# Flamingo block on one core: the first attention's value products joined to one block per quad, spread anew, with two places for the copied values

## The edit

In the first attention the eight products of a quad stand in one slot instead of two neighbouring ones: quads 0 to 2 go from slots 6+7, 10+11, 14+15 to slots 7, 11, 14, and quad 3 from slots 2+3 of the next step to its slot 4. The projections go from slot 1 to 2, the transposed maxima from 5 to 6, and ScalarE's copies follow (projections 1 to 3, maxima 5 to 6, last half of the values 3 to 4). On VectorE the statistics go from slot 0 to 2, the reciprocals from 0 to 4, the copied values from 10 to 9, the normalization from 13 to 12. `OS` has two places by the parity of the batch, in both attentions, with one semaphore for each place that counts both transfers out of it; so the copy of a batch waits for the transfers of the batch two before, and reciprocals and normalization wait for both transfers.

```diff
--- before.py
+++ after.py
@@ -41,7 +41,7 @@
 TOP = 1e30
 
 
-QK_OUT, MX_OUT, OS_FIRST, OS_LAST = 1, 5, 11, 3
+QK_OUT, MX_OUT, OS_FIRST, OS_LAST = 3, 6, 11, 4
 
 
 TERMS = ((0, 0), (1, 0), (2, 0), (0, 1), (1, 1), (0, 2))
@@ -91,10 +91,10 @@
         self.n0 = NB if before else 0
         if before:
             self.ldc, self.sp, self.mrow = before.ldc, before.sp, before.mrow
-            self.den, self.num, self.rT = before.den, before.num, before.rT
+            self.sent, self.rT = before.sent, before.rT
         else:
             self.ldc, self.sp, self.mrow = slots("ldc", U), slots("sp", 2), slots("mrow", 2)
-            self.den, self.num, self.rT = (one(w) for w in ("den", "num", "rT"))
+            self.sent, self.rT = slots("sent", 2), one("rT")
         if self.first:
             self.kp, self.yb = one("kp"), one("yb")
 
@@ -240,10 +240,10 @@
         if within(b4):
             w.wait_ge(A.oe, (NQ // 2) * (b4 + 1))
             w.wait_ge(A.rr, b4)
-            e.dma_start(M["dn"][:, 0:2 * H], M["OS"][1:98:32, 0:NQ, :]).then_inc(A.den, 16)
+            e.dma_start(M["dn"][:, 0:2 * H], M["OS"][b4 % 2][1:98:32, 0:NQ, :]).then_inc(A.sent[b4 % 2], 16)
             on = M["on" + A.name]
             w.wait_ge(A.pm, b4 - len(on) + 1)
-            e.dma_start(on[b4 % len(on)][:, :], M["OS"][0:P:NQ, 0:NQ, :]).then_inc(A.num, 16)
+            e.dma_start(on[b4 % len(on)][:, :], M["OS"][b4 % 2][0:P:NQ, 0:NQ, :]).then_inc(A.sent[b4 % 2], 16)
         if within(b2):
             if A.first:
                 shift_rows()
@@ -343,9 +343,8 @@
 
     def values_out(b, half):
         w.wait_ge(A.pv, NQ * b + 2 * half + 2)
-        w.wait_ge(A.den, 16 * (A.n0 + b))
-        w.wait_ge(A.num, 16 * (A.n0 + b))
-        e.activation(M["OS"][:, 2 * half:2 * half + 2, :], M["O"][:, :].rearrange("p (g t) -> p g t", g=2),
+        w.wait_ge(A.sent[b % 2], 32 * ((A.n0 + b) // 2))
+        e.activation(M["OS"][b % 2][:, 2 * half:2 * half + 2, :], M["O"][:, :].rearrange("p (g t) -> p g t", g=2),
                      ACT.Copy).then_inc(A.oe, 1)
 
     def exponentials(b, k):
@@ -539,14 +538,14 @@
             scores(t, k)
             if A.first:
 
-                if k == 1 and within(b0):
+                if k == 2 and within(b0):
                     projections(b0)
-                if k in (2, 3) and within(b4):
-                    values(b4, 3, k - 2)
-                if k == 5 and within(b2):
+                if k == 4 and within(b4):
+                    values(b4, 3, 0, 1)
+                if k == 6 and within(b2):
                     maxima(b2)
-                if k in (6, 7, 10, 11, 14, 15) and within(b3):
-                    values(b3, k // 4 - 1, k % 2)
+                if k in (7, 11, 14) and within(b3):
+                    values(b3, (7, 11, 14).index(k), 0, 1)
                 if k == 9 and within(b2):
                     context(b2)
                 if k == 12 and within(b5):
@@ -628,13 +627,13 @@
             e.tensor_tensor(part_of(S, 2), Q, part_of(S, 1), ALU.subtract).then_inc(A.res2, 1)
 
     def reciprocals(b):
-        w.wait_ge(A.den, 16 * (A.n0 + b + 1))
+        w.wait_ge(A.sent[b % 2], 32 * ((A.n0 + b) // 2 + 1))
         w.wait_ge(A.rT, 16 * (A.n0 + b))
         e.reciprocal(M["rdn"][:, 0:2 * H], M["dn"][:, 0:2 * H]).then_inc(A.rr, 1)
 
     def normalized(b):
         on = M["on" + A.name][b % len(M["on" + A.name])]
-        w.wait_ge(A.num, 16 * (A.n0 + b + 1))
+        w.wait_ge(A.sent[b % 2], 32 * ((A.n0 + b) // 2 + 1))
         w.wait_ge(A.rb, b + 1)
         e.tensor_tensor(on[:, :], M1[:, 256:512], on[:, :], ALU.mult).then_inc(A.on, 1)
 
@@ -658,13 +657,13 @@
             if A.first:
                 if b0 == 0 and k == 0:
                     first_normed()
-                if k == 0 and within(bn):
+                if k == (0 if t < 0 else 2) and within(bn):
                     statistics(bn)
                 if b0 == 0 and k in (2, 3):
                     parts(0, k - 2)
-                if k == 0 and within(b5):
+                if k == 4 and within(b5):
                     reciprocals(b5)
-                if k == 10 and within(b2):
+                if k == 9 and within(b2):
                     w.wait_ge(A.vt, b2 + 1)
                     w.wait_ge(A.pv, NQ * (b2 - 1))
                     w.wait_ge(M["w_w"], M["n_w"])
@@ -673,7 +672,7 @@
                         o = M["VA"][b2 % 2][:, a, 0:H, 0:32:NQ].rearrange("p (g c) r -> p c g r", c=4)
                         got = e.tensor_tensor(o, v(M1[:, 128 * a:128 * a + 128]), v(M["bv"][:, :]), ALU.add)
                     got.then_inc(A.va, 1)
-                if k == 13 and within(b5):
+                if k == 12 and within(b5):
                     normalized(b5)
             else:
 
@@ -2094,7 +2093,7 @@
     Cbs = sb("Cb", [P, U, T])
     M["Cb"] = [Cbs[:, n, :] for n in range(U)]
     M["Xn"], OS, M["rd"] = sb("Xn", [P, T]), sb("OS", [P, 8, T]), sb("rd", [P, T])
-    M["OS"] = OS[:, 0:4, :]
+    M["OS"] = [OS[:, 4 * n:4 * n + 4, :] for n in range(2)]
     PXs = sb("PX", [P, 4, 1024])
     M["PX"] = [PXs[:, n, :] for n in range(4)]
     M["big0"], M["big1"] = (PXs[:, 2 * n:2 * n + 2, :].rearrange("p a c -> p (a c)") for n in range(2))
```

## The program it belongs to

```python
def _L0_xattn_ref(x, c, Wq, bq, Wk, bk, Wv, bv, Wo, bo):     # 16 heads of 8 channels, T = 256
    q = einsum('oc,bct->bot', Wq, x) + bq[None, :, None]
    k = einsum('oc,bct->bot', Wk, c) + bk[None, :, None]
    v = einsum('oc,bct->bot', Wv, c) + bv[None, :, None]
    ...
    scores = einsum('bhkt,bhks->bhts', q, k) * SCALE
    p = softmax(scores, axis=-1)
    out = einsum('bhts,bhks->bhkt', p, v)
    return einsum('oc,bct->bot', Wo, out) + bo[None, :, None]
...
x = x + tanh(g_xattn[0]) * _L0_xattn_ref(_layernorm(x), ctx, ...)   # first attention
x = x + tanh(g_ffn[0]) * _L0_ffn_ref(_layernorm(x), ...)            # 32 experts
x = x + tanh(g_xattn[1]) * _L1_xattn_ref(_layernorm(x), ctx, ctx, gamma)   # 8 heads of 16
x = x + tanh(g_ffn[1]) * _L1_ffn_ref(_layernorm(x), ...)            # 8 experts
```

## Baseline

| | before |
|---|---|
| median of 3 runs | 729.23 us (725.5 to 729.38) |
| profiled execution | 726.51 us, span 724.7 us |
| TensorE busy | 648.5 us (89%) |
| VectorE busy | 514.1 us (71%) |
| ScalarE busy | 385.1 us (53%) |
| GpSimd busy | 353.8 us (49%) |

### One profiled run, no edit

The page is one execution under the profiler, slowest core; times in us unless marked ns, Lnnn a source line. Parts: engine busy times, 40 slices in busy tenths (PEclk is TensorE's granted clock), DMA queues, the critical chain, the costliest instruction groups (busy, mean ns, idle before and its releaser), DMA issues.

```text
span 724.7 us, 13953 instructions
## 1 busy us (share of the span) xinstructions
PE 648.5 (89%) x4737; PEld 349.1 (48%) x4738; DVE 514.1 (71%) x1238; ACT 385.1 (53%) x808; POOL 353.8 (49%) x409
## 2 busy tenths in 40 slices
PE   3898999999999999988853888899988999999997
PEld 1233444443433336777530434454543367777755
DVE  3797989999899389845246899899873863333336
ACT  2167888888888645345321566676743203444430
POOL 3846657566322110177277887652010036777735
PEclk9999999999999999999985899999999999999999
DMA  6945455556542292055553678775218412222228
GB/s 150 221 128 132 133 138 137 160 161 177 155 110 67 82 302 57 1 175 148 171 177 108 179 216 217 202 199 178 84 40 253 104 41 68 86 87 88 69 90 290
DMA packets 110153, 101.14 MB, mean 140 GB/s; under 512 B 26344, under 2 KB 95629, under 8 KB 109611
## 3 DMA queue, kind: packets, MB, share of 16 engines
q1 hardware_dynamic: 100259, 80.52, 39.5%
q0 software_dynamic: 8352, 18.74, 9.1%
q10 hardware_dynamic: 1472, 0.99, 0.6%
HBM read 58.49 MB, written 24.40 MB: 114 GB/s over the span
## 4 chain that ended last, share of the span: by engine, by line
PE 51%; DVE 15%; POOL 9%; issue 8%; DMA 8%; SPq 5%; ACT 1%; POOLq 0%; DVEq 0%
PE O L483 9%; PE S L438 7%; PE ST L1574 6%; POOL spare L308 4%; PE ST L446 3%; DVE mx L602 3%; PE M L1591 2%; PE S L1591 2%; DMA PX<-xn,TI 2%; PE M L525 2%; SPq L185 2%; PE M L532 2%; PE ST L1486 2%; DMA QS<-mxT 2%; SPq L173 2%
## 5 line engine op out<-in xcount | busy, mean ns | idle before, releaser
L602 DVE TENSOR_REDUCE mx<-S 128x2 f32<-128x512 f32 x384 | 246.9, 681 | 33.8 <-PE S L438 32.8
L356 ACT ACTIVATE PX<-ST 128x512 f32<-128x512 f32 x384 | 213.1, 593 | 53.4 <-PE ST L446 49.8
L438 PE MATMUL S<-QS 62*128 62x256 bf16 (+1 forms) x768 | 148.0, 293 | 21.6 <-DVE mx L602 12.1
L446 PE MATMUL ST<-QS 64*128 64x256 bf16 (+1 forms) x768 | 138.7, 278 | 6.6 <-DMA QS<-mxT 5.5
L483 PE MATMUL O<-PX,VA 128*32 128x256 f32 x1536 | 123.2, 394 | 0.0
L438 PEld LDWEIGHTS S<-QS 62*128 62x128 bf16 (+1 forms) x768 | 53.7, 98 | 126.1 <-DVE mx L602 60.3
L308 POOL DMA_INDIRECT spare<-ye,GI x64 | 68.2, 1065 | 26.8 <-issue 12.7
L446 PEld LDWEIGHTS ST<-QS 64*128 64x128 bf16 (+1 forms) x768 | 57.2, 97 | 22.9 <-DMA QS<-mxT 6.9
L1692 POOL DMA_INDIRECT PX<-xn,TI x39 | 39.7, 1019 | 52.7 <-DVE K1n L1886 37.2
L815 POOL DMA_INDIRECT PX<-xn,TI x32 | 33.2, 1038 | 53.5 <-DVE spare L1201 44.1
L1574 PE MATMUL ST<-EGU,Cb 128*128 x156 | 52.7, 460 | 0.3 <-ACT Cb L1647 0.3
(11 more groups left out here) (296 smaller groups left out, 1122.1 us busy)
## 6 DMA issues: line engine op xcount, KB each, us to landing
QS<-QKs SPq DMA_DIRECT2D x93, 128.0 KB
QS<-keys SPq DMA_DIRECT2D x16, 512.0 KB, 5.3
keys<-spare SPq DMA_DIRECT2D x96, 64.0 KB, 2.1
QS<-QKs SPq DMA_DIRECT2D x93, 64.0 KB
EGU<-in_ew SPq DMA_DIRECT2D x16, 256.0 KB, 4.3
xn<-spare SPq DMA_DIRECT2D x8, 512.0 KB, 10.8
ye<-QKc SPq DMA_DIRECT2D x32, 128.0 KB, 2.2
VA<-in_val SPq DMA_DIRECT2D x16, 256.0 KB, 2.8
```

The lines of the kernel that those rows point to most:

```text
L356: e.activation(M["PX"][n // 2 % 4][:, 512 * (n % 2):512 * (n % 2) + 512], M["ST"][n % 3][:, :], ACT.Exp, scale=A.scale).then_inc(A.exp, 1)
L438: got = e.matmul(M["S"][n % 3][:, 256 * a:256 * a + 256], QS[:, 0, 128 * a:128 * a + 128], QS[:, 1, :], start=True, stop=True)
L446: got = e.matmul(M["ST"][(H * t + k) % 3][:, 256 * a:256 * a + 256], QS[:, 1, 128 * a:128 * a + 128], QS[:, 0, :], start=True, stop=True)
L602: e.tensor_reduce(M["mx"][b % 2][:, :, A.row_of_max(head)], M["S"][n % 3][:, :].rearrange("p (a s) -> p a s", a=2), AX.X, ALU.max, negate= ...
```

## Measured

New time over old: 1.0267, so slower.

The changed kernel is slower: 746.4 us median (742.95 to 754.29, 10 runs) against 726.71 us for the kernel before, measured beside it (722.95 to 729.38, 10 runs). The ratio is 1.0267, 95% interval 1.0239 to 1.0296. The profiled spans are 742.2 and 724.7 us. Each ratio compares only the runs that no slow state of the chip lengthened, so it can differ a little from the ratio of the two medians.

A forecast was written before the change was run, and what follows sets the result against it. TensorE was taken to set the pace, VectorE having some 9% of room. Savings of 0.6 us a step over 16 steps, counted as 8 us, plus 2.5 us of context waits, led to 721 us, range 712 to 730.

The forecast's parts named there:

- The side that was named as a danger: Reciprocals four slots later hold up key stores and context load in SyncE's queue: 737 us; chance of slower 0.12.
- each switch between bf16 and f32 products: On TensorE in a first-attention step: some 0.1 us per switch, 0.3 us from twelve f32 blocks becoming nine.
- each second half: Second half of a quad directly following the first on TensorE: estimated saving 0.07 us for each of four quads.
- the 8 us forecast: First attention: 0.6 us a step, some 9 us over 16 steps, counted as 8 because VectorE follows not fully.
- The second place for the copied values: Two places for ScalarE's copies: claimed to give almost nothing, as no ScalarE wait for those transfers was seen.
- Moving the keys product a slot later: Projections one slot later in the first attention: claimed to remove TensorE's small wait for the context, 2.5 us in all.

## Review

### Why the prediction was wrong

**The main cause of the loss.** The reciprocals moved from slot 0 to slot 4 and closed a circle through SyncE's queue that is longer than a step. SyncE issues its transfers in one fixed order, and the transfer of the reciprocals stands fifteen issues, 9.55 us, ahead of the next batch's context load. The load lands 2.3 us later, TensorE's keys product in slot 2 waits for it, and 2.6 us after that product starts the reciprocals of slot 4 release the queue again. In that turn the circle took 14.5 us; the nine turns from the first to the tenth transfer of reciprocals took 14.1 to 15.9 us. In the kernel before the reciprocals of a step stood ahead of its keys product, so they did not wait for its load. Start of that transfer in the kernel before, three turns running, with one context load between and the keys product that used it:

```profile
108.45 0.59 SPq L210 DMA_DIRECT2D rT<-rdn  x1
...
118.50 0.53 SPq L165 DMA_DIRECT2D Cb<-in_ctx  x1
...
121.35 0.59 SPq L210 DMA_DIRECT2D rT<-rdn  x1
...
134.58 0.59 SPq L210 DMA_DIRECT2D rT<-rdn  x1
```
```profile
120.77 0.70 PE L510 MATMUL M<-Cb,Wk 128*128 128x256 f32 x2
```

From the first to the tenth of these transfers the mean distance was 13.28 us before ((186.6 - 67.11) / 9) and 14.97 us after ((205.5 - 70.8) / 9): nine times 1.7 us is 15 of the 17.5 us between the two profiled spans. Some 1.2 of these 1.7 us are the circle at full clock (14.5 against 13.3 us); the rest is in part a lower clock behind the waits, told below. TensorE's wait for the context load rose from 2.5 to 19.9 us (80 to 230 us). With the reciprocals alone put back in slot 0 the changed kernel took 725.75 us instead of 746.4. With them alone moved in the kernel before it took 767.39 instead of 727.5 us; there the keys product stands a slot earlier, and in the turn that was read 8.3 us went from the issue of the load to the next reciprocals instead of 4.9 (126.97 to 131.91). With the context load alone moved ahead of the key stores, and the reciprocals left late, it took 719.35 us. So the cause of the loss is the way from the reciprocals through the queue to the load, not the late reciprocals as such.

**The forecast, 721 us, took TensorE as what sets the pace after the change too.** This is the step that failed: the sum put the waits behind the late reciprocals at nothing. TensorE's busy time of 39.30 in 40 us was true of the old order; after the change it was 34.82. The way from the reciprocals through the queue to the load was there before, but nothing led back from the load to the next reciprocals within the step (reciprocals in slot 0, keys product in slot 1). And there was next to no room on it: in the kernel before the load was issued at 118.50 us and the product ran at 120.77 us, 2.27 us later, the time that such a load needs to land. The change made this way three slots shorter, four by the reciprocals less one by the later product, and by putting the reciprocals behind the product it closed the circle.

**The side that was named as a danger was the right mechanism, with too small a size.** It said that the late reciprocals hold up key stores and context load in the same queue, gave 737 us by an assumed 0.5 us of waiting a step beyond the gain, and gave a slower kernel a chance of 0.12. The step grew by 1.7 us. The size could have been read from the trace before: 10.05 us from the transfer of the reciprocals to the load (108.45 to 118.50), 2.3 us of landing and, as an estimate, three slots of 0.8 us are over 14 us, against 13.0 us of a step. A forecast that names such a circle has to add it up before it sets the odds.

**Joining the products does save TensorE time, about as much as was forecast.** The forecast gave 0.1 us for each switch between bf16 and f32 products and 0.07 us, an assumed figure, for each second half, together 0.6 us a step. A whole quad in the kernel after:

```profile
119.22 1.07 PE L482 MATMUL O<-PX,VA 128*32 128x256 f32 x16
120.22 0.28 PE L437 MATMUL S<-QS 62*128 62x256 bf16 x1
```

It takes 1.00 us to the next scores, where two halves took 0.57 us each, so 0.14 us for each second half, twice the assumed figure. Over eight steps of each kernel, first before and then with the reciprocals back in slot 0 and the context load ahead of the stores (717.06 us), TensorE was busy for:

```profile
82.48:186.60 104.12, 101.80 (x1134) 42.17 (x1132) 94.32 (x182) 88.85 (x176) 64.43 (x88) 1.00 0.56 153
```
```profile
78.97:180.19 101.22, 96.68 (x1126) 46.94 (x1128) 92.72 (x182) 86.56 (x174) 64.03 (x87) 0.98 0.58 158
```

That is 12.73 against 12.08 us a step, 0.64 us less. The step itself fell by less, from 13.02 to 12.65 us, as TensorE was idle more. With the context load alone moved ahead and the reciprocals late the changed kernel is 1.2% faster than the kernel before (719.35 us, ratio 0.9879, interval 0.9833 to 0.9925). So the gain that was forecast was there and was hidden by the loop. One rival was not run: the kernel before with the load moved ahead. As an estimate it could not have given the whole 8 us: TensorE was idle there for 2.3 of 104.12 us, 0.3 us a step, and 16 steps of that are under 5 us. A changed kernel with the reciprocals in slot 0 took 725.75 us, and 732.81 us with its products in halves again; that these 7 us are near the 8 us forecast is in part chance, as the halves stood there in another order than before, partly beside the projections and the maxima.

**The second place for the copied values gives nothing: right for the kernel before.** Alone there it gave 728.0 against 726.61 us, ratio 1.0017, interval 0.9987 to 1.0047. With the reciprocals late and a single place ScalarE waited 8.6 us in 150 us for the transfers out of it, a wait that the changed kernel does not show; what the second place is worth there was not run.

**Moving the keys product a slot later was to remove the waits for the context: wrong.** That wait was 2.5 us in the trace before and 19.9 us after. The load came so late that a slot more did not reach. By the order the move should have helped in another way, as it brings the product nearer to the reciprocals and so shortens the circle; this was not run alone.

**The chain of waits names a wrong link here.** In the kernel after it goes from GpSimd's last key part to a key store:

```profile
122.74 0.68 POOL spare L278
123.43 0.23 SPq L185
```

The store had already begun at 123.08 us, before that part was done, and by the program it stores the batch whose parts were ready one step before (L278 at 106.90 us). If GpSimd held the loop, putting the reciprocals back would not have helped. What released the queue, the reciprocals, stands in the waits of SyncE's queue, 24.1 us against 9.5 us before. The Trainium skill, page "Perfetto Trace Analysis", section "Optimization Strategies", says that when the matmul engine idles because it waits for others, those that block the critical path are to be optimized. The trace agrees: TensorE waited 19.9 us for the context load, and what blocked the path was the order of SyncE's issues.

### What to carry to other kernels

When an operation moves in a software pipeline, list what each in-order queue waits for, in its order, and add up every circle from one wait through the issues behind it to the engine and back; it must be shorter than a step, here 13 us. A queue whose load arrives just when it is wanted (here 2.27 us from issue to use, 2.3 us to land) has no room, even if the profile shows no large wait. Put the load that the next step needs ahead of stores that nobody waits for: here that turned a loss of 2.7% (746.4 us) into a gain of 1.2% (719.35 us).

### What the runs showed of the hardware

Issues in a row added up. Most transfers took SyncE about 0.6 us to issue and six key stores 3.78 us, while one store landed 2.1 us after its issue began. The Trainium skill, page "DMA: Bandwidth & Descriptors", section "Issuing engines are not separate DMA queues", says that starting transfers from several engines saves only the sequencer's time to start them, usually small beside the transfer. For a single store the trace agrees, 0.6 of 2.1 us. In sum the time was not small here: fifteen issues in a row took 9.55 us and stood in the circle that set the step. A second issuing engine was not tried.

Behind its waits for the load TensorE often ran at a lower clock. In the kernel after, it had stood for 1.68 us in front of a keys product; the granted clock from 114 to 118 us was 0.57, so mostly at the lower level of 1.2 GHz, and a joined quad took 1.70 us instead of 1.00:

```profile
114.12 1.15 PE L509 MATMUL M<-Cb,Wk 128*128 128x256 f32 x2 [1.68 <-DMA Cb<-in_ctx]
...
116.17 1.77 PE L482 MATMUL O<-PX,VA 128*32 128x256 f32 x16
117.87 0.28 PE L437 MATMUL S<-QS 62*128 62x256 bf16 x1
```

That step took 15.85 us between two transfers of reciprocals (101.57 to 117.42), the next one, whose slots 3 and 4 ran at full clock after a wait of 1.38 us, 14.49 us. In the 4 us behind the ten keys products the clock was lower six times and full four times, and the length of the wait alone does not tell which: after 2.59 us it stayed at 1.00 (68 to 72 us), after 1.54 us it was 0.58 (158 to 162 us). From 80 to 230 us the granted clock was 0.93 after and 1.00 before. The Trainium skill, page "Perfetto Trace Analysis", section "Matmul Optimizations", says that the matmul engine scales its power with its use, so that its matmuls should run back to back. The trace agrees as far as the clock shows it: from 110 to 150 us it was busy for 34.82 of 40 us at 0.91 granted after, and for 39.30 us at 1.00 before.
